# A decoder layer on one core: half of the up expert factors fetched by SyncE, up products merged, down second product in four column groups

## What was changed

SyncE takes the four up units of a group that POOL copied, and brings them by a DMA each from the table in device memory, at register addresses; POOL takes the two that DVE copied, and ACT keeps its two. The first product of pair v and the second of pair v-1 are one PE step, with their matmuls alternating. The groups' halves are swapped for the gathered tiles, and the second product writes the opposite half of the PSUM partitions. The down second product writes four groups of 32 PSUM partitions where it wrote two, and its drain is two copies in place of one. The whole `ORDER` is another one.

```diff
-CHOOSERS = {"pool": {"up": range(0, 4), "dn": range(8, 16)},
-            "dve": {"up": range(4, 6), "dn": range(0, 4)},
+CHOOSERS = {"sync": {"up": range(0, 4), "dn": range(0)},
+            "pool": {"up": range(4, 6), "dn": range(8, 16)},
+            "dve": {"up": range(0), "dn": range(0, 4)},
             "act": {"up": range(6, 8), "dn": range(4, 8)}}
-LOADED = 4
+HELD = 32
...
-pv.5@2 second.4@3 first.5@3 catch_a.6@2 exp.7@2 keep_out.5@2 turn_b.6@2 weigh.5@3 catch_b.6@2 scale.7@2 inverse@1
...
+v_keep.3@2 choose_act.7@3 choose_act.8@3 score.5@2 cross.0@1 lane.0@1 turn_b.3@2 f.2@1 catch_b.3@2 up.2@3 pv.3@2
+mask.5@2 choose_sync.8@3 turn_a.4@2 choose_act.9@3 k.0@1 choose_pool.9@3 weigh.2@3 f_keep.2@1 cumulate@1 product_q@1
...
-F_USERS = ("ln3_turn", "first", "dn_first", "y_turn")
-G_USERS = ("logits_up", "spread_up", "second", "router_dn", "spread_dn", "dn_second", "y_turn")
+F_USERS = ("ln3_turn", "up", "dn_first", "y_turn")
+G_USERS = ("logits_up", "spread_up", "up", "router_dn", "spread_dn", "dn_second", "y_turn")
...
-            return dst[:, k, il], src[:, half]
+            return dst[:, k, il], src[:, 1 - half]
...
+        def loaded(units):
+
+            return min(4, HELD // len(units))
...
-                row = half * F1 + k * D1
+                row = (1 - half) * F1 + k * D1
...
+            at_sp, units = {}, CHOOSERS["sync"]["up"]
+
+            def choose(c, g):
+
+                v, half = divmod(g, 2)
+                sp.wait_ge(offsets_ready[0], c + 1)
+                fetch_offsets(at_sp, mybir.EngineType.SP, g, "sync")
+                after(sp, second_done[0], at(c, UP_PAIRS, v - UP_SLOTS + 1))
+                for unit in units:
+                    n, k = divmod(unit, TOPK)
+                    row = (1 - half) * F1 + k * D1
+                    sp.dma_start(chosen_up[v % UP_SLOTS][row:row + D1, n * 2 * F1:(n + 1) * 2 * F1],
+                                 t["experts_up"][:, bass.ds(at_sp[g % loaded(units), unit], 2 * F1)])\
+                      .then_inc(brought[v % UP_SLOTS], 16)
...
+            def up(c, v):
+
+                if v < UP_PAIRS:
+                    take_f("up", v, c)
+                    if v == 0:
+                        pe.wait_ge(own_act, at(c, 8, 8))
+                        pe.wait_ge(own_dve, at(c, 8, 8))
+                    for name in choosers_of("up"):
+                        if name != "sync":
+                            pe.wait_ge(chosen[name][0], at(c, UP_GROUPS, 2 * v + 2))
+                    turn, slot = divmod(c * UP_PAIRS + v, UP_SLOTS)
+                    pe.wait_ge(brought[slot], (turn + 1) * 2 * 16 * len(CHOOSERS["sync"]["up"]))
+                w = v - 1
+                if w >= 0:
+                    take_g("up", v, c)
+                    wait_f(pe, "up", w, c)
                 for p in range(UP_TOK):
-                    m, b = v * UP_TOK + p, (2 * p + 1) * F1
-                    for half in range(2):
-                        rows = slice(half * F1, (half + 1) * F1)
-                        mm = pe.matmul(F[rows, p * F1:(p + 1) * F1], own[rows, m * F1:(m + 1) * F1],
-                                       chosen_up[v % UP_SLOTS][rows, b:b + F1], start=True, stop=True)
-                mm.then_inc(first_done[0], 1)
-
-            def second(c, v):
-                take_g("second", v, c)
-                wait_f(pe, "first", v, c)
-                for p in range(UP_TOK):
-                    a = 2 * p * F1
-                    for half in range(2):
-                        rows = slice(half * F1, (half + 1) * F1)
-                        mm = pe.matmul(G[rows, p * F1:(p + 1) * F1], W_up[v % 2][rows, p * F1:(p + 1) * F1],
-                                       chosen_up[v % UP_SLOTS][rows, a:a + F1], start=True, stop=True)
-                mm.then_inc(second_done[0], 1)
+                    m, a, b, one = v * UP_TOK + p, 2 * p * F1, (2 * p + 1) * F1, slice(p * F1, (p + 1) * F1)
+                    halves = [slice(half * F1, (half + 1) * F1) for half in range(2)]
+                    if v < UP_PAIRS:
+                        for rows in halves:
+                            mm = pe.matmul(F[rows, one], own[rows, m * F1:(m + 1) * F1],
+                                           chosen_up[v % UP_SLOTS][rows, b:b + F1], start=True, stop=True)
+                        if p == UP_TOK - 1:
+                            mm.then_inc(first_done[0], 1)
+                    if w >= 0:
+                        for rows, other in zip(halves, halves[::-1]):
+                            mm = pe.matmul(G[other, one], W_up[w % 2][rows, one],
+                                           chosen_up[w % UP_SLOTS][rows, a:a + F1], start=True, stop=True)
+                        if p == UP_TOK - 1:
+                            mm.then_inc(second_done[0], 1)
 
...
-                for u in range(DN_TOK // 2):
+                for odd in (0, 1):
                     for k in range(TOPK):
-                        n = u * TOPK + k
-                        for j in (0, 1):
-                            y = G[j * D1:(j + 1) * D1, 0:DN_TOK * D1].rearrange("p (e u o) -> p u e o", e=2, o=D1)
-                            mm = pe.matmul(y[:, u], W_dn[:, (j * 8 + n) * D1:(j * 8 + n + 1) * D1],
+                        for u, j in ((odd, 0), (odd, 1), (odd + 2, 0), (odd + 2, 1)):
+                            n = u * TOPK + k
+                            to = (u // 2 * 2 + j) * D1
+                            y = G[to:to + D1, 0:4 * D1].rearrange("p (e u o) -> p u e o", e=2, o=D1)
+                            mm = pe.matmul(y[:, u % 2], W_dn[:, (j * 8 + n) * D1:(j * 8 + n + 1) * D1],
                                            chosen_dn[(2 * i + j) % DN_SLOTS][:, n * 2 * D1:(n + 1) * 2 * D1]
                                            .rearrange("p (e o) -> p e o", e=2),
                                            start=(k == 0), stop=(k == TOPK - 1))
...
-                rows = DN_TOK * 4
-                dve.tensor_copy(yT[:, :, i * rows:(i + 1) * rows].rearrange("p d (n r) -> p n r d", r=4),
-                                G[0:F1, 0:DN_TOK * D1].rearrange("p (n r d) -> p n r d", r=4, d=8)).then_inc(g_kept, 1)
+                to = yT[:, :, :].rearrange("p d (i e w s) -> p i w e s d", i=DN_PAIRS, e=2, w=2)
+                for w in range(2):
+                    last = dve.tensor_copy(to[:, i, w], G[w * F1:(w + 1) * F1, 0:4 * D1].rearrange("p (e s d) -> p e s d", e=2, d=8))
+                last.then_inc(g_kept, 1)
```

More of the change, by code:

```diff
@@ L80 @@
[L80 to L89, removed]
@@ new lines @@
+mask.5@2 choose_sync.8@3 turn_a.4@2 choose_act.9@3 k.0@1 choose_pool.9@3 weigh.2@3 f_keep.2@1 cumulate@1 product_q@1
+keep_out.3@2 catch_a.4@2 choose_sync.9@3 choose_sync.10@3 turn_b.4@2 pre.1@3 exp.5@2 k_keep.0@1 up.3@3 score.6@2
+choose_act.10@3 choose_act.11@3 catch_b.4@2 scale.5@2 pv.4@2 mask.6@2 pre.2@3 turn_a.5@2 x2_bias@3 k.1@1
+choose_sync.11@3 choose_sync.12@3 weigh.3@3 choose_sync.13@3 up.4@3 choose_sync.14@3 choose_sync.15@3 exp.6@2
+cross.1@1 catch_a.5@2 choose_act.12@3 keep_out.4@2 scale.6@2 turn_b.5@2 score.7@2 catch_b.5@2 pv.5@2 choose_act.13@3
@@ new lines @@
+choose_act.14@3 pre.3@3 choose_pool.10@3 choose_pool.11@3 choose_pool.12@3 choose_pool.13@3 turn_a.6@2 catch_a.6@2
+choose_pool.14@3 weigh.4@3 mask.7@2 up.5@3 weigh.5@3 exp.7@2 keep_out.5@2 turn_b.6@2 catch_b.6@2 lane.1@1 pre.4@3
+k.2@1 up.6@3 scale.7@2 k_keep.1@1 pv.6@2 choose_act.15@3 turn_a.7@2 catch_a.7@2 k_keep.2@1 weigh.6@3 pre.5@3
+keep_out.6@2 Q@1 choose_pool.15@3 up.7@3 turn_b.7@2 inverse@1 catch_b.7@2 pv.7@2 weigh.7@3 pre.6@3 up.8@3 power@1
+keep_out.7@2 wo.0@2 wo.1@2 root@1 pre.7@3 x1.0@1 x1.1@1 ln2_stats.0@1 ln2_stats.1@1 ln2_root@1 load_x ln2.0@1 ln2.1@1
@@ new lines @@
+turn2@1 gelu@3 k.3@1 x2.0@2 xnT2@1 router_dn@3 logits_dn.0@3 k_keep.3@1 logits_dn.1@3 logits_dn.2@3 logits_dn.3@3
+x2.1@2 ln3_stats@2 ln3_root@2 ln3@2 ln1_stats ln3_turn@2 part@3 fold@3 top_dn@3 ln1_root ln1 gap_dn@3 q.0@1 v.0@1
+q_keep.0@1 weights_dn@3 spread_dn@3 keep_dn@3 ln3_keep@2 score.0@1 x1_bias@1 v_keep.0@1 mask.0@1 choose_dve.16@3
+logits_up@2 q.1@1 q.2@1 top_up@2 choose_pool.16@3 choose_act.16@3 choose_pool.17@3 choose_dve.17@3 exp.0@1 scale.0@1
+gap_up@2 weights_up@2 choose_act.17@3 choose_act.18@3 choose_dve.18@3 choose_dve.19@3 score.1@1 q_keep.1@1 q_keep.2@1
@@ new lines @@
+turn_a.0@1 catch_a.0@1 choose_act.19@3 q.3@1 spread_up@2 turn_b.0@1 turn1 mask.1@1 dn_first.0@3 keep_up@2 catch_b.0@1
+choose_sync.0@2 choose_sync.1@2 dn_weigh.0@3 score.2@1 dn_second.0@3 choose_pool.18@3 choose_pool.19@3 choose_sync.2@2
+choose_sync.3@2 choose_pool.20@3 choose_pool.21@3 exp.1@1 pv.0@1 q_keep.3@1 scale.1@1 xnT1 dn_first.1@3
+choose_sync.4@2 choose_sync.5@2 v.1@1 turn_a.1@1 v.2@1 choose_dve.20@3 choose_sync.6@2 choose_sync.7@2 choose_act.20@3
+mask.2@1 dn_weigh.1@3 y_keep.0@3 choose_act.21@3 own_act@2 choose_dve.21@3 catch_a.1@1 v_keep.1@1 exp.2@1 v_keep.2@1
@@ new lines @@
```

(52 more changed lines are left out.)

5 lines of the change are left out of this document (removed).

## The computation

```python
def kmoe(x_flat, W_router, A, B, scale, bias, d_in1, d_in2, d_out1, d_out2, top_k):
    logits = x_flat @ W_router.T
    vals, idx = jax.lax.top_k(logits, top_k)
    probs = jax.nn.softmax(vals, axis=-1)
    xs = x_flat.reshape(-1, d_in1, d_in2)
    Ag = A[idx]
    Bg = B[idx]
    Y = jnp.einsum('nkoi,nij,nkpj->nkop', Ag, xs, Bg)
    out = jnp.einsum('nkop,nk->nop', Y, probs).reshape(-1, d_out1 * d_out2)
    return out * scale + bias

h = kmoe(x_flat, W_up, A_up, B_up, scale_up, bias_up, D1, D2, F1, F2, TOP_K)
h = jax.nn.gelu(h, approximate=False)
y = kmoe(h, W_down, A_down, B_down, scale_down, bias_down, F1, F2, D1, D2, TOP_K)
```

## Where the time went without the edit

| | before |
|---|---|
| time, median of 3 | 1412.85 us (1409.89 to 1414.78) |
| profiled execution, its time / its span | 1414.63 / 1412.7 us |
| mean granted TensorE clock | 0.969 of full speed |
| PE busy (weight load) | 1317.5 us, 93% (1056.5 us, 75%) |
| DVE / ACT / POOL busy | 1102.0 us, 78% / 1081.2 us, 77% / 772.4 us, 55% |
| chain of waits by engine | PE 53%, DVE 24%, issue 12%, ACT 4% |
| DMA, mean over the span | 18 GB/s |

### Profiler output for the unedited kernel

How to read it: one execution, slowest core, us unless ns; L and a number is a source line. 1 busy time by engine, 2 the same in 40 slices (tenths; PEclk the granted TensorE clock), 3 DMA queues, 4 the chain that set the end, 5 groups by cost and what they waited for, 6 DMA issues and landing times.

```text
span 1412.7 us, 48697 instructions
## 1 busy us (share of the span) xinstructions
PE 1317.5 (93%) x15442; PEld 1056.5 (75%) x15442; DVE 1102.0 (78%) x4099; ACT 1081.2 (77%) x3126; POOL 772.4 (55%) x2382
## 2 busy tenths in 40 slices
PE   6799999999999999999999999999999999998654
PEld 5667787877778787777878777777878777776544
DVE  1366879797987979798897979789797979888543
ACT  2457797878879697887979788897978788796732
POOL 3113647474755737375573747466473737555453
PEclk9899999999999999999999999999999999999666
DMA  9100000000000000000000000000000000000000
GB/s 287 29 16 1 17 3 17 10 10 17 10 17 3 17 10 18 9 10 17 2 17 10 17 10 11 17 10 18 2 17 10 17 10 10 10 2 10 2 9 9
DMA packets 18577, 26.04 MB, mean 18 GB/s; under 512 B 2194, under 2 KB 17171, under 8 KB 18067
## 3 DMA queue, kind: packets, MB, share of 16 engines
q1 hardware_dynamic: 18322, 22.93, 5.5%
HBM read 18.73 MB, written 4.19 MB: 16 GB/s over the span
## 4 chain that ended last, share of the span: by engine, by line
PE 53%; DVE 24%; issue 12%; ACT 4%; DVEq 2%; POOL 2%; POOLq 1%; ACTq 0%
PE P L713 8%; DVE chosen_up L336 6%; PE P L681 4%; PE X L768 4%; PE PT L768 4%; PE P L670 3%; PE G L849 3%; DVE probs L986 3%; PE F L838 3%; PE PT L733 3%; PE G L807 3%; PE X L755 3%; PE P L692 2%; PE F L867 2%; DVE chosen_dn L350 2%
## 5 line engine op out<-in xcount | busy, mean ns | idle before, releaser
L336 POOL COPY chosen_up<-experts 32x128 f32 x1024 | 358.1, 350 | 157.1 <-issue 91.9
L350 POOL COPY chosen_dn<-experts 64x64 f32 x1024 | 222.8, 273 | 198.3 <-issue 179.6
L573 ACT ACTIVATE probs<-probs,neg_max 128x128 f32<-128x128 f32 (+1 forms) x512 | 226.3, 444 | 115.4 <-DVE neg_max L986 114.3
L336 ACT COPY chosen_up<-experts 32x128 f32 x512 | 151.5, 296 | 28.7 <-PE G L849 19.7
L336 DVE COPY chosen_up<-experts 32x128 f32 x512 | 163.0, 318 | 12.7 <-issue 4.2
L986 DVE CUSTOM_DVE_ANT_0 probs<-S,distance 128x128 f32<-128x128 f32 (+1 forms) x512 | 151.7, 351 | 14.8 <-PE S L727 13.5
L733 PE MATMUL PT<-ident,probs 128*128 128x128 f32 x768 | 135.5, 285 | 7.8 <-DVE probsT L993 4.5
L612 ACT ACTIVATE hT<-h 64x1024 f32<-64x1024 f32 x64 | 126.6, 1979 | 6.7 <-DVE h L1114 5.4
L1004 DVE TENSOR_TENSOR probs<-probs,rinv 128x768 f32<-128x768 f32 x128 | 127.1, 993 | 4.4
L692 PE MATMUL P<-wv,ctxT 128*128 128x256 f32 x512 | 122.4, 382 | 0.1
L681 PE MATMUL P<-ctxT,wk 128*128 128x256 f32 x512 | 122.4, 382 | 0.0
(11 more groups left out here) (131 smaller groups left out, 2948.5 us busy)
## 6 DMA issues: line engine op xcount, KB each, us to landing
x<-in_x SPq DMA_DIRECT2D x16, 256.0 KB, 2.7
ctxT<-in_ctxT SPq DMA_DIRECT2D x16, 256.0 KB, 2.7
out<-x2b SPq DMA_DIRECT2D x16, 256.0 KB, 2.2
experts<-in_experts_up SPq DMA_DIRECT2D x2, 1024.0 KB, 19.2
wk<-in_xWk SPq DMA_DIRECT2D x1, 1024.0 KB
wo<-in_xWo SPq DMA_DIRECT2D x1, 1024.0 KB
wv<-in_xWv SPq DMA_DIRECT2D x1, 1024.0 KB, 7.6
wq<-in_xWq SPq DMA_DIRECT2D x1, 1024.0 KB, 9.7
```

Of the source, the lines that this page charges most:

```text
L336: last = copy(to[row:row + D1, n * 2 * F1:(n + 1) * 2 * F1], experts_up[k][:, bass.ds(held[g % LOADED, unit], 2 * F1)])
L350: last = copy(dst, src.rearrange("p (m c) -> p m c", m=2))
L573: act.activation(probs[:, e % 4, lo:hi], probs[:, e % 4, lo:hi], ACT.Exp, bias=neg_max[:, e % 4, rt:rt + 1], scale=-1.0, accum_out=rsum[:, ...
```

## On the chip

Faster: a run takes 2.8% less time than it did.

| | before | changed |
|---|---|---|
| time, median | 1413.69 us (1409.89 to 1414.78) | 1374.16 us (1370.06 to 1379.66) |
| ratio to before, 95% interval | | 0.9719 (0.9676 to 0.9763) |
| span of the profiled execution | 1412.7 us | 1369.2 us |
| PE busy / idle (span less busy) | 1317.5 / 95.2 us | 1235.1 / 134.1 us |
| DVE / ACT / POOL busy | 1102.0 / 1081.2 / 772.4 us | 971.8 / 1076.6 / 613.4 us |

Each column is the median of four executions. The change makes the kernel 2.8% faster. The profiled span fell by 43.5 us: PE's busy time fell by 82.4 us, and its idle time rose by 38.9 us.

What follows compares the result with a forecast made beforehand. TensorE's work was taken to bound the kernel. About 55% of a possible 7.5 us per batch, 4.1 us, times 16 batches gave 65 us off 1412.7 us: 1348 us, range 1295 to 1402.

Steps and rivals of the forecast that it cites:

- TensorE's work bounds the kernel, so its savings are the gain: In the steady stretch PE is busy 98.8%, DVE and ACT about 85%; PE's saving of 65 us was taken as the gain.
- may give some back: Unchanged ACT, and the merged up step's joint wait for both F and G, might return part of the gain; no size given.
- The products' saving: Up products in four quadrants, down second product in more column groups: 4.1 us per batch, 65 us over 16 batches.
- The router's rows: Router products of 64 columns, 71 ns in one column group and 33 ns with two, taken to show what groups are worth.
- Relief of DVE and POOL: DVE loses 512 copies, 163 us, POOL about half of 358 us; nothing off PE, but DVE's waits shorten.
- The two-copy drain of down: Draining the down product in two copies costs under 1 us of DVE per batch.
- The way to slower that was named: SyncE's 64 fetches per batch at 1.4 us need 90 us against a period of 80: near 1570 us; slower 0.15.

## Review

### Why the prediction was right in its direction, and its gain too large

**What made the kernel faster.** TensorE needs 82.4 us less busy time for the same products (1317.5 to 1235.1 us), and the new order lets a little over half of it reach the end: 38.9 us come back as idle time of PE, and the profiled span falls by 43.5 us. The changed products and fetches do not do it by themselves: with both in the old order the kernel took 1413.95 us, 0.9990 of before (0.9973 to 1.0007); in the new order they take 1374.16 us, 0.9719 (0.9676 to 0.9763). Nor does the new order owe nothing to the products: within it, with only the down second product back in two column groups, the kernel took 1396.20 us, about 22 us more. What the new order does with the old products and copies was not tried, so how much of the gain it could make without them stays open.

**The step "TensorE's work bounds the kernel, so its savings are the gain": incomplete, and this is the step that missed.** PE was 98.8% busy in the steady stretch, which was read as "what PE sheds, the kernel sheds". The sum for the time, 1412.7 less 65 us, had no term for new waits, and 38.9 of the 82.4 us that PE shed came back as such. In the changed kernel nearly all of them are waits for SyncE's fetches (35.8 us). The prediction looked at the fetches only by their sum in a batch, as something that either binds or costs nothing. What it named as what "may give some back", without a size, gave little: PE's waits for ACT were 16.8 us before and 16.4 us after, and the merged step waited 2.9 us for the drain of G and 3.0 us for the weighting that frees F. In the old order the same step fails for another reason. With only the products changed, in that order and with the old copies, PE's busy time fell by 64.9 us and the time rose by 1.3%, to 1429.36 us: idle time rose by 74.6 us, most of it for DVE, PE's waits for which rose from 48.9 to 107.7 us. Here the merged step's wait for the drain of G was 18.6 us. A share of 98.8% tells what binds now; it does not tell how far the next engine is behind. DVE at 85.5% and ACT at 83.6% in the same row were the warning.

**The products' saving: right mechanism, 65 us estimated, 82.4 us measured.** The router's rows (71 ns per 64-column product in one column group, 33 ns in two) carried over: the down second product went from 34 to 20.4 ns per record in four groups, 29.1 us in all. The up steps went from 157.25 to 103.94 us. By the numbers of the old kernel's rows, a halving of both would have saved 5.3 + 2.2 us per batch, of which 55% was taken, 4.1 us; the measured saving is 82.4/16 = 5.15 us per batch. A part was not foreseen at all: with the step merged and the products not interleaved, the same instructions took 136.84 us, so having one step in place of two saves 20.4 us, and the four quadrants 32.9 us. The Trainium skill, in "TensorEngine Tiling (Array Packing)", section "Tiling Modes", lists 128x32 as four tiles and 64x64 as four tiles that operate independently. The trace agrees in kind, and not with a full halving from two tiles to four: 73.5/44.4 = 1.66 for the column groups, 136.84/103.94 = 1.32 for the quadrants.

**That the forecast came as near as it did is partly luck.** It put the saving 17.4 us too low and the new waits at nothing, where they were 38.9 us. With the saving as measured and still no term for waits, the same sum would have given 1412.7 - 82.4 = 1330.3 us, 44 us from the measured 1374.16 us; the forecast of 1348 us was 26 us from it.

**Relief of DVE and POOL "removes nothing from PE" but "shortens its waits": right in both halves.** With the fetches alone, in the old order, DVE had 158 us less work and the kernel took 1423.05 us, 0.6% more than before. Added to the changed products in that order, the relief brought the ratio from 1.0126 to 0.9990, 1.4% less: PE's waits for DVE fell from 107.7 to 47.1 us, and 52.6 us of waits for the fetches took their place. So relief is worth something once the products are quicker. In the new order it was not measured by itself: with POOL and DVE copying there, DVE at SyncE's places, the kernel took 1571.37 us, which says that these places do not suit DVE. The two-copy drain of down, put at under 1 us of DVE per batch, cost 0.9 us (971.8 against 957.6 us of DVE's busy time in 16 batches, with the old down product and drain put back).

**What was given back.** Of the changed kernel's waits of PE, 35.8 us are for fetched tiles, a wait that the kernel before could not have, and 21.9 us are for DVE's weighting of the down products, where before it was 7.9. The fetched tiles are late because SyncE takes long over each and works in order: a fetch of 16 KB at a register address holds it for 0.56 to 0.62 us, 64 of them for about 38 us of every batch, and half of these stand behind the store and the context load. Of the chain of what ended last, SyncE's fetches hold 14% of the span. With eight slots in place of four the kernel took 1372.10 us, no difference, and PE still waited 33.0 us, so slots are not what holds the fetches. With eight slots and all fetches put ahead of the context load it took 1579.07 us, since the context then came late (190.8 us of waits). With half of the fetches given back to POOL it took 1451.36 us, PE waiting 87.8 us for POOL. So the 35.8 us are located, but what the kernel would take without them was reached by no run. That a quicker PE only meets this wait sooner is seen where the products were merged but not interleaved: 35.2 us more of PE's busy time cost about 8 us (1382.30 us), with 21.7 us of waits for fetches in place of 35.8.

**Why the old order got nothing.** With products and fetches together in the old order PE waited 52.6 us for fetched tiles, in single waits of up to 4.1 us. The last 24 fetches of a batch stood behind the store there; with the fetches at other places in the old order nothing was measured. The granted clock fell behind a wait of 3.36 us: 0.77 in the 4 us that held it, 0.50 in the next 4 us, 0.88 in the third. PE was busy for 1266.7 us with the same products that take 1235.1 us in the new order; this 31.6 us, with 11.7 us more idle time, is the whole distance between the two profiled executions (1412.5 and 1369.2 us). Between 600 and 1000 us the granted clock was 0.97, 0.97, 0.95 and 1.00 there, and 1.00 throughout in the changed kernel. The clock is the likely cause of the 31.6 us, and no run isolates it. For it speaks that the single matmuls grew longer: added up line by line they took 1502.5 us against 1468.3 us in the changed kernel, while with the products alone in the old order, at a mean clock of 0.965, they took 1471.8 us. Against it as the only cause speaks that PE's busy time was 17.5 us above the changed kernel's in that last run too, at the same clock; but PE stopped 179 times there, against 96 and 95 times in the two others. The Trainium skill, in "TensorE: Matmul & The Clock Gate", section "What's actually happening", tells of the same two states, 1.2 GHz when idle and 2.4 GHz when busy; the trace agrees, with 0.50 behind the wait and 1.00 in the steady stretch.

**The way to slower that was named, fetches at 1.4 us each, about 1570 us: its condition did not hold, its place was right.** A fetch took 0.56 to 0.62 us of SyncE, so the fetches take about 38 us of SyncE in a batch of some 78 us (the same up step starts at 684.5 and at 762.15 us). They do not bind by their sum, but they come late where the up steps are dense: nine of these, up to the last of a batch, start between 684.5 and 711.7 us, about 3.4 us apart, against SyncE's 4.9 us per pair in the second half of a batch.

### What to carry to other kernels

When one engine is 98% busy and others 85%, a saving on the first is worth something only as far as the others' deadlines can move with it; change the order of the steps together with the costs, and judge neither alone (here -2.8% all together, +1.3% for the products alone, +0.6% for the fetches alone, nothing for both in the old order, with the fetches where POOL had copied). Matmuls of small tiles gain by being put beside each other in different column groups or quadrants, and merging two short steps gains by itself; read their cost as busy time over the tile, since per-line sums count interleaved groups twice. For an engine that only issues transfers, compare the time of a burst with the spacing of its users, not the sum with the period, and look at what else stands in its order.

### What the runs showed of the hardware that was not expected

- A transfer of 32 rows of 512 bytes from memory at a register address held SyncE for 0.56 us with its address arithmetic, 0.32 us of it in the DMA instruction itself (median of 32; the longest took 1.27 us), and landed 1.6 us after its issue. The DMA instructions of the store and the context load, of 256 KB each, took 0.41 us. So sixteen times the bytes took about a third more to issue, and a good part of what a fetch costs SyncE is not the DMA instruction.
- Merging up steps with the same instructions, not interleaved, saved 20.4 us of PE's busy time on them (157.25 to 136.84 us): 16 steps of a batch became 9, 112 fewer in 16 batches, 0.18 us for each step saved.
- With products and fetches together in the old order, a wait of PE of 3.36 us for a fetch stood in 4 us of which PE was busy for 0.64; the granted clock was 0.77 there and 0.50 in the next 4 us, in which PE was busy throughout. In the changed kernel six waits for fetches of at most 3.0 us, between 600 and 1020 us, left it at 1.00 in every 100 us up to 1000 us.
